# A two-layer graph network on one core: layer 1's three edge stages become one pass

## The edit

The new function layer1_edges takes the place of the score, maximum and sum stages. The 220 groups pass through a ring of 20 slots. One gather per tile brings key, value and a flag (516 floats) into the slot. TensorE makes key plus relation in PSUM from two matmuls for each tile (a one-hot of the relation against the relations, the identity against the gathered keys), fetches the queries, and also turns the one-hots of the destination to the layout that the sum wants. ScalarE copies queries and one-hots out of PSUM; VectorE multiplies and reduces. For each batch of 10 groups (80 rows of 128) a chain of 31 VectorE steps with small matmuls between finds the maximum of each destination; where a destination goes on from the batch before, the sums kept so far are rescaled. The weights come from one exponential per batch, ScalarE scales all the values of a group (eight activations) 15 steps after its scores, and the sums follow one step later. Before it, layer 0's node stage writes keys and values to one table only, a flag column, and the rows x, which layer 1's node stage loads again with the values. The tables of slot values, keys and values by themselves are gone.

```diff
                     sp.wait_ge(s.kv_kept, (c + 1) * CW)
-                    sp.dma_start(t.key_dram[bass.ds(c * CW * P, CW * P), :].rearrange("(w p) m -> p w m", p=P), keys[:, :, :]).then_inc(s.k_out, 16)
-                    sp.dma_start(t.val_dram[bass.ds(c * CW * P, CW * P), :].rearrange("(w p) m -> p w m", p=P),
-                                 t.val[:, bass.ds(c * CW, CW), :]).then_inc(s.v_out, 16)
                     both = t.both_dram[bass.ds(c * CW * P, CW * P), :].rearrange("(w p) m -> p w m", p=P)
                     sp.dma_start(both[:, :, 0:D], keys[:, :, :]).then_inc(s.k_out, 16)
-                    sp.dma_start(both[:, :, D:D + VROW], t.val[:, bass.ds(c * CW, CW), :]).then_inc(s.v_out, 16)
+                    sp.dma_start(both[:, :, D:2 * D], vals[:, :, :]).then_inc(s.v_out, 16)
+                    sp.wait_ge(s.normed, (c + 1) * CW)
+                    sp.dma_start(t.x_dram[bass.ds(c * CW * P, CW * P), :].rearrange("(w p) m -> p w m", p=P),
+                                 t.x[:, bass.ds(c * CW, CW), :]).then_inc(s.x_out, 16)
...
+                sp.wait_ge(s.flagged, CH)
+                sp.dma_start(t.both_dram[:, 2 * D:KVROW].rearrange("(w p) m -> p w m", p=P), t.flag[:, :, :]).then_inc(s.v_out, 16)
...
+                    wait_count(pool, s.summed, g - RING + 1)
+                    pool.sem_inc(s.turn, 1)
+                    for q in range(TPG):
+                        pool.indirect_dma_start(kv[:, b, q, 0:KVROW], None, t.both_dram,
+                                                bass.IndirectOffsetOnAxis(ap=at[:, b // BATCH, b % BATCH * TPG + q:b % BATCH * TPG + q + 1],
+                                                                          axis=0)).then_inc(t.kv_in[b], 16)
...
+                def queries(r, b):
+                    g, h = RING * r + b, b % SL
+                    win = pe.value_load(t.dst_win[0:1, bass.ds(g, 1)], min_val=0, max_val=NW - 1)
+                    query = t.table[:, bass.ds(win, 1), 0:D].rearrange("p a m -> p (a m)")
+                    pe.wait_ge(s.hots, g + 1)
+                    wait_count(pe, s.query_kept, g - 1)
+                    for q in range(TPG):
+                        last = mm(ps_q[b % 2][:, q, :], hot_t[:, h, q * P:(q + 1) * P], query, start=True, stop=True)
+                    last.then_inc(s.query_ready, 1)
+
+                def keys(r, b):
+                    g, h = RING * r + b, b % SL
+                    pe.wait_ge(s.hots, g + 1)
+                    wait_count(pe, s.multiplied, g - 1)
+                    pe.wait_ge(t.kv_in[b], 16 * TPG * (r + 1))
+                    for q in range(TPG):
+                        mm(ps_k[b % 2][:, q, :], hot_r[:, h, q * P:(q + 1) * P], rel4[:, :, :].rearrange("p h f -> p (h f)"), start=True, stop=False)
+                        last = mm(ps_k[b % 2][:, q, :], t.ident[:, :], kv[:, b, q, 0:D], start=False, stop=True)
+                    last.then_inc(s.keys_ready, 1)
+                    wait_count(pe, s.hot_kept, g)
+                    for q in range(TPG):
+                        last = turn(ps_h[:, q, :], hot_t[:, h, q * P:(q + 1) * P], t.ident[:, :])
+                    last.then_inc(s.turned, 1)
+
+                def sums(r, b, lag):
+                    g, slot = RING * r + b - lag, (b - lag) % RING
+                    pe.wait_ge(s.scaled, g + 1)
+                    wait_count(pe, s.kept, g - 1)
+                    for q in range(TPG):
+                        last = mm(ps_s[slot % 2][:, 0:SLOTW - D], kv[:, slot, q, 0:P], kv[:, slot, q, D:SLOTW], start=q == 0, stop=q == TPG - 1)
+                    last.then_inc(s.summed, 1)
+
+                def step(r, b):
+                    if live(r, b, 0):
+                        keys(r, b)
+                    if live(r, b, SUM_LAG):
+                        sums(r, b, SUM_LAG)
+                    if live(r, b, -1):
+                        queries(r if b < RING - 1 else r + 1, (b + 1) % RING)
+                    at0 = chain_of(r, b, 0)
+                    if at0:
+                        k = at0[0]
+                        pe.wait_ge(s.chain, CHAIN * k + 2)
+                        wait_count(pe, s.factored, k)
+                        turn(ps_c[0:ROWS, 0:P], masked[:, :, :].rearrange("p h n -> p (h n)"), t.ident[:, :])
+                        turn(ps_c[0:ROWS, P:2 * P], key4[:, :, :].rearrange("p h n -> p (h n)"), t.ident[:, :]).then_inc(s.rows_turned, 1)
+                    at1 = chain_of(r, b, 1)
+                    if at1:
+                        k = at1[0]
+                        pe.wait_ge(s.chain, CHAIN * k + 6)
+                        pe.wait_ge(s.keys_kept, k + 1)
+                        one = t.ident[0:ROWS, 0:ROWS]
+                        mm(ps_c[0:1, 0:ROWS], top[:, 0:1], one, start=True, stop=True)
+                        mm(ps_c[0:1, ROWS:2 * ROWS], top[:, P - 1:P], one, start=True, stop=True)
+                        mm(ps_c[0:1, 2 * ROWS:3 * ROWS], key_row[:, 0:1], one, start=True, stop=True)
+                        mm(ps_c[0:1, 3 * ROWS:4 * ROWS], key_row[:, P - 1:P], one, start=True, stop=True).then_inc(s.ends_out, 1)
+                    at2 = chain_of(r, b, 2)
+                    if at2:
+                        k = at2[0]
+                        pe.wait_ge(s.chain, CHAIN * k + 21)
+                        for side in range(2):
+                            mm(ps_c[0:ROWS, 320 + side:321 + side], carry[:, side, :, :].rearrange("p h n -> p (h n)"), t.ones[0:1, 0:1],
+                               start=True, stop=True)
+                        mm(ps_c[:, 324:324 + HEADS], lane_row[:, :], down[:, :], start=True, stop=True).then_inc(s.carried, 1)
+                    at3 = chain_of(r, b, 3)
+                    if at3:
+                        k = at3[0]
+                        pe.wait_ge(s.chain, CHAIN * k + 28)
+                        turn(ps_c[:, 400:400 + ROWS], top[:, :], t.ident[0:ROWS, 0:ROWS]).then_inc(s.maxed, 1)
+                queries(0, 0)
...
+                def scale(r, b, lag):
+                    slot = (b - lag) % RING
+                    act.wait_ge(s.weighed, 2 * r + (b - lag) // BATCH + 1)
+                    for q in range(TPG):
+                        for h in range(HEADS):
+                            v = kv[:, slot, q, D + h * HD:D + (h + 1) * HD]
+                            last = nc.scalar.activation(v, v, ACT.Copy, scale=kv[:, slot, q, WT + h:WT + h + 1])
+                    last.then_inc(s.scaled, 1)
+
+                def keep_query(r, b):
+                    g = RING * r + b
+                    act.wait_ge(s.query_ready, g + 1)
+                    wait_count(act, s.scored, g - 1)
+                    nc.scalar.activation(prod[:, b % 2, :, :], ps_q[b % 2][:, :, :], ACT.Copy).then_inc(s.query_kept, 1)
...
+                        act.wait_ge(s.turned, RING * r + b + 1)
+                        nc.scalar.activation(kv[:, b, :, 0:P], ps_h[:, :, :], ACT.Copy).then_inc(s.hot_kept, 1)
...
+                    at4 = chain_of(r, b, 4)
+                    if at4:
+                        k, _, slot = at4
+                        act.wait_ge(s.chain, CHAIN * k + 29)
+                        nc.scalar.activation(kv[:, slot:slot + BATCH, :, WT:SLOTW].rearrange("p g q h -> p (g q) h"),
+                                             shifted[:, :, :].rearrange("p h n -> p n h"), ACT.Exp, scale=float(HD) ** -0.5).then_inc(s.weighed, 1)
...
+                def one_hots(r, b):
+                    g, h = RING * r + b, b % SL
+                    dve.wait_ge(wide_in[h], 32 * (RING // SL * r + b // SL + 1))
+                    wait_count(dve, s.turned, g - SL + 1)
+                    ts(hot_t[:, h, :], wide[:, h, 0, :], t.win_lane[:, bass.ds(g, 1)], None, ALU.is_equal)
+                    ts(hot_r[:, h, :], wide[0:RELS, h, 1, :], t.lane[0:RELS, 0:1], None, ALU.is_equal).then_inc(s.hots, 1)
+
+                def multiply(r, b):
+                    dve.wait_ge(s.keys_ready, RING * r + b + 1)
+                    dve.wait_ge(s.query_kept, RING * r + b + 1)
+                    tt(prod[:, b % 2, :, :], prod[:, b % 2, :, :], ps_k[b % 2][:, :, :], ALU.mult).then_inc(s.multiplied, 1)
+
+                def reduce(r, b):
+                    n = b % BATCH * TPG
+                    dve.wait_ge(s.multiplied, RING * r + b + 1)
+                    v.tensor_reduce(score[:, b // BATCH, :, n:n + TPG].rearrange("p h q -> p q h"),
+                                    prod[:, b % 2, :, :].rearrange("p q (h f) -> p q h f", h=HEADS), AX.X, ALU.add).then_inc(s.scored, 1)
+
+                def add_group(r, b, lag):
+                    g, slot = RING * r + b - lag, (b - lag) % RING
+                    win = dve.value_load(t.dst_win[0:1, bass.ds(g, 1)], min_val=0, max_val=NW - 1)
+                    sums = t.acc[:, bass.ds(win, 1), 0:SLOTW - D].rearrange("p a f -> p (a f)")
+                    dve.wait_ge(s.summed, g + 1)
+                    wait_count(dve, s.kept, g)
```

(174 more changed lines are left out.)

506 lines of the change are left out of this document (145 added, 361 removed).

## What the kernel has to compute

```python
enh = node_features + 0.1 * query_emb[None, :]
Q = (enh @ Wq + bq).reshape(N, H, D)      # H = 4 heads, D = 64
K = (enh @ Wk + bk).reshape(N, H, D)
V = (enh @ Wv + bv).reshape(N, H, D)
rel = rel_w[edge_relations]               # 64 relations
mod_k = K[src] + 0.2 * rel[:, None, :]
scores = jnp.einsum('ehd,ehd->eh', Q[dst], mod_k) / D ** 0.5
seg_max = jax.ops.segment_max(scores, dst, num_segments=N)
ex = jnp.exp(scores - seg_max[dst])
denom = jax.ops.segment_sum(ex, dst, num_segments=N)
w = ex / denom[dst]
agg = jax.ops.segment_sum(w[:, :, None] * V[src], dst, num_segments=N)
deg = jax.ops.segment_sum(jnp.ones((src.shape[0],), jnp.float32), dst, num_segments=N)
msgs = jnp.where(deg[:, None, None] > 0, agg, V)
out = msgs.reshape(N, H * D) @ Wo + bo
```

## The kernel as it stood

| | before |
|---|---|
| median of 3 runs (lowest to highest) | 2343.52 us (2338.2 to 2345.08) |
| the profiled execution, its time | 2340.54 us |
| its span in the profile | 2338.8 us |
| mean granted TensorE clock | 0.818 |
| busy: TensorE matmul / weight load | 1720.2 us (74%) / 1170.4 us (50%) |
| busy: VectorE / ScalarE / GpSimd | 1675.2 us (72%) / 1423.1 us (61%) / 1432.7 us (61%) |
| moved by DMA | 386.30 MB, mean 165 GB/s |

### One profiled run, no edit

How to read it: one execution, slowest core, us unless ns; L and a number is a source line. 1 busy time by engine, 2 the same in 40 slices (tenths; PEclk the granted TensorE clock), 3 DMA queues, 4 the chain that set the end, 5 groups by cost and what they waited for, 6 DMA issues and landing times. The chain is left out here.

```text
span 2338.8 us, 53348 instructions
## 1 busy us (share of the span) xinstructions
PE 1720.2 (74%) x7086; PEld 1170.4 (50%) x7087; DVE 1675.2 (72%) x5176; ACT 1423.1 (61%) x7547; POOL 1432.7 (61%) x1993
## 2 busy tenths in 40 slices
PE   7689887878887639996967778777774066666686
PEld 5567665666666426664424445444542044444443
DVE  1994487777776549999407777777776478888667
ACT  2123587776776539994217877877874068788610
POOL 1000377777777759994017777777772088888672
PEclk8667899888888869998977877777675589999855
DMA  3033356555556349993349898889993056566601
GB/s 98 6 116 143 98 172 166 153 156 151 152 149 148 87 118 270 270 268 108 127 132 267 263 266 257 265 266 259 264 251 96 3 175 178 174 182 182 119 11 44
DMA packets 405939, 386.30 MB, mean 165 GB/s; under 512 B 104368, under 2 KB 364974, under 8 KB 405766
## 3 DMA queue, kind: packets, MB, share of 16 engines
q1 hardware_dynamic: 346054, 216.70, 35.2%
q0 software_dynamic: 59840, 169.14, 22.4%
HBM read 271.70 MB, written 120.64 MB: 168 GB/s over the span
## 5 line engine op out<-in xcount | busy, mean ns | idle before, releaser
L656 POOL DMA_INDIRECT rows_by_src<-layer_edges_row,layer_edges_at x440 | 433.2, 985 | 223.4 <-issue 221.9
L1125 ACT ACTIVATE layer_scores_prod<-layer_scores_prod 128x64 f32<-128x64 f32 x1760 | 423.3, 242 | 137.0 <-DVE layer_scores_prod L1095 135.2
L1051 PE MATMUL layer_scores_ps_q<-all_table,layer_scores_hot 128*128 x880 | 352.1, 540 | 151.9 <-DVE layer_scores_hot_r L1078 150.5
L1038 POOL DMA_INDIRECT layer_scores_key<-keys,layer_scores_at x220 | 208.7, 949 | 195.9 <-DVE layer_scores_at L1082 129.2
L1125 ACT ACTIVATION_READ_ACCUMULATOR layer_scores_prod<-layer_scores_prod (+1 forms) x1760 | 328.4, 187 | 0.0
L614 PE MATMUL layer_edges_ps_f<-all_table,layer_edges_hot 128*128 x880 | 282.1, 448 | 51.9 <-ACT layer_edges_row L641 49.9
L1397 PE MATMUL layer_sum_ps<-layer_sum_rhs,layer_sum_hot 128*128 128x261 f32 x880 | 228.4, 400 | 122.4 <-POOL layer_sum_rhs L1320 89.7
L1051 PEld LDWEIGHTS layer_scores_ps_q<-all_table,layer_scores_hot 128*128 128x128 f32 x880 | 205.6, 258 | 202.8 <-issue 169.9
L746 PE MATMUL layer_sum_ps<-layer_sum_rhs,layer_sum_hot 128*128 128x260 f32 x880 | 221.4, 410 | 57.2 <-POOL layer_sum_rhs L714 57.1
L1397 PEld LDWEIGHTS layer_sum_ps<-layer_sum_rhs,layer_sum_hot 128*128 128x128 f32 x880 | 157.9, 192 | 192.7 <-issue 172.7
L1038 POOL DMA_INDIRECT layer_scores_both<-keys_and_values,layer_scores_at x220 | 209.1, 950 | 67.0 <-issue 66.4
(11 more groups left out here) (275 smaller groups left out, 3285.3 us busy)
## 6 DMA issues: line engine op xcount, KB each, us to landing
layer_sum_rin<-rows_by_src SPq DMA_DIRECT2D x220, 264.0 KB, 3.1
values_by_slot<-layer_scores_both SPq DMA_DIRECT2D x110, 260.0 KB
layer_sum_vin<-values_by_slot SPq DMA_DIRECT2D x110, 260.0 KB, 2.7
layer_edges_wide<-edge_rows SPq DMA_DIRECT2D x220, 128.0 KB
layer_scores_wide<-edge_rows SPq DMA_DIRECT2D x220, 128.0 KB
rows_by_src<-prepare_neutral SPq DMA_DIRECT2D x50, 264.0 KB
rows_by_src<-layer_edges_row,layer_edges_at POOLq DMA_INDIRECT x440
all_edge<-edge_records SPq DMA_DIRECT2D x220, 8.0 KB
```

Source lines behind the costliest of these rows:

```text
L656: pool.indirect_dma_start(t.rows_dram, bass.IndirectOffsetOnAxis(ap=at[:, b, q:q + 1], axis=0), row[:, b, q, :], None, bounds_check=NROWS - 1,
L1038: pool.indirect_dma_start(gathered(b, q), None, t.key_dram if b % 2 == 0 else t.both_dram, bass.IndirectOffsetOnAxis(ap=at[:, b, q:q + 1], ...
L1051: nc.tensor.matmul(ps_q[b % BANKS][:, q, :], hot[:, b, q * P:(q + 1) * P], t.table[:, bass.ds(win, 1), 0:D].rearrange("p a m -> p (a m)"), ...
L1125: last = nc.scalar.activation(terms, terms, ACT.Copy, accum_out=t.score[:, bass.ds(g * TPG + q, 1), h])
```

## Forecast, written ahead of the run

TensorE was to bound the pass: 3.9 us records, 0.3 transposes, 0.15 chain matmuls, 0.25 waits, 4.6 us for each of 220 groups, 1012 us, plus 30 filling and draining: 1042 against 988. Forecast 2395 us, range 2270 to 2530.

## On the chip

The edit cost 5.5% of the run time.

The kernel after takes 2465.76 us (median of 4 runs, 2462.03 to 2492.78) against 2342.12 us before (4 runs). The ratio is 1.0554, with a 95% interval from 1.0477 to 1.063, so it is slower. The profiled execution took 2466.19 us, its span is 2464.4 us.

The account below looks back on a forecast made before the run.

Parts of the forecast that it names:

- TensorE would set the pace: In the merged pass TensorE, at 4.6 us a group, was to be the limit; ScalarE 3.7 and VectorE 3.4 fit below.
- Sixteen float32 records: Eight float32 matmuls a group on TensorE, two records each, were priced at 0.245 us back to back, 3.9 us.
- Transposes 0.3 us: The two transposes a group on TensorE were estimated at 0.3 us.
- Chain matmuls and waits: Per group, the batch chain's small matmuls were put at 0.15 us, TensorE's waits for VectorE's chain at 0.25.
- 30 us of filling and draining: Filling and draining the pass, the last groups at ScalarE's pace, was to add about 30 us to 1012.
- A few us more at the stage ends: Flag column and reloads of x and values were to add a few us at stage ends, against two barriers less.
- The strongest way to the other side: Records at 0.22 us and a wholly hidden chain: group 4.1 us, pass 930, kernel 2285; faster had chance 0.27.
- A clock near full: With TensorE nearly always busy, clock near full, not the score stage's 0.74; at 0.9 the pass takes 100 us more.

## Afterwards

### Why the prediction failed on the size

The main cause of the slowdown is on TensorE, which sets the pace of the merged pass. There relation matmuls with weights of 64 rows alternate with matmuls of 128 rows, and at each change the next weights are not loaded ahead of their matmul. Four changes a group cost 0.77 us. With the relation's weights padded to 128 rows by zeros, and nothing else changed (the padded kernel), a group fell from 4.48 to 3.71 us and the kernel from 2465.76 to 2292.13 us, which is below the 2339.46 us of the kernel before beside it. These 174 us are more than the whole slowdown of 124 us. With both relation matmuls of a group put ahead of its two key matmuls, so with two changes instead of four, 0.38 us a group was left and the kernel took 2391.47 us.

The Trainium skill, TensorEngine Tiling, section Key Properties, says that changing the tiling mode, and not just the tile, drains TensorE. Its section Available Configurations lists tiles of 64 rows as 2x row tiling, beside those of 128 rows as no row tiling. The cost at each change between 64 and 128 rows, 0.19 us here, fits that. Whether these matmuls count as two tiling modes, and whether TensorE drains at the change, no trace here shows: they show the load that starts late.

Point by point:

- *TensorE would set the pace, ScalarE (3.7 us a group) and VectorE (3.4 us) fitting below it.* Right: TensorE was busy 97% of the middle of the pass, ScalarE 59% and VectorE 58%. Both took 2.9 us of each 4.94. ScalarE's part was put too high because 0.333 us is the mean length of one scaling, and scalings overlap: 877 of them took 229.9 us in the sum stage before, 0.262 each.
- *Sixteen float32 records (two for each matmul) at 0.245 us, 3.9 us.* This step failed, in two ways that partly cancel. It had one price for every record. With all weights alike, the 16 records took 3.71 - 0.22 = 3.49 us, 0.218 each, so the price was 0.43 us a group too high. And the sum had no term for the change between 64 and 128 rows of weights, 0.77 us. Together the records took 4.26 us, 0.34 more than forecast.
- *Transposes 0.3 us.* They took 0.22 (from the start of the first to that of the sums).
- *Chain matmuls and waits 0.15 + 0.25 us.* A group took 4.94 us on average against 4.48 without chain work, so the chain, its waits and the lower clock cost 0.46. The size was nearly right. With the chain spread over one step more the kernel took 2413.76 us, 52 us less.
- *4.6 us a group, 30 us of filling and draining, 1042 us in all.* It was 4.94 us and 1125 us: of the 83 us missing, (4.94 - 4.6) x 220 = 75 come from the group and the rest from filling, draining and the rounding of the stretches.
- *A few us more at the stage ends, against two barriers less.* The stages before the pass took 12 us less and layer 1's nodes as long as before. That 12 us gain was not forecast, and no run takes it apart.
- *The strongest way to the other side: records at 0.22 us, the chain wholly hidden, 4.1 us a group, 2285 us.* The padded kernel ends close to that: 0.218 us, 4.20 us a group on average (between the first and the last batch's opening, as the 4.94) and 2292 us. It differs from the kernel after only in the rows of the relation's weights. But only the record's price came as told. The forecast's own terms make 16 x 0.22 + 0.3 = 3.8 us, and 4.0 with the chain's 0.15, not 4.1, and the chain did not hide: it, its waits and the clock cost 4.20 - 3.71 = 0.49 us. That the totals agree is in part luck.
- *A clock near full instead of 0.74.* Right: 0.97 in the middle of the pass, with TensorE busy 97% of it.

The time was 2466 us, within the range of 2270 to 2530, and slower as forecast. But the change was 124 us, more than twice the 52 forecast. The right sign was luck: it came from a price too high. With 3.49 us for the records and the other terms as they were, a group would have been put at 4.19 us, the pass at 952 and the kernel at about 2307, an estimate on the wrong side of 2343.52.

Both errors left signs in the trace of the kernel before. Its sum stage works in bursts of eight records with TensorE idle between them; from the second record of a burst on they start 0.219 to 0.225 us apart, while the busy time of a burst, 2.00/8 = 0.25 us a record, holds the slower first one and the tail of the last. Its score stage already has relation weights of 64 rows behind query weights of 128, and their load starts with the matmul, at 1500.20 both. There the type changes too (bf16 behind float32), so those lines don't tell the two apart.

```profile
1987.68 2.00 PE L1397 MATMUL layer_sum_ps<-layer_sum_rhs,layer_sum_hot 128*128 128x261 f32 x8 [0.82 <-POOL layer_sum_rhs L1320]
1500.20 0.50 PE L1056 MATMUL layer_scores_ps_r<-layer_scores_rel,layer_scores_hot_r 64*128 64x64 bf16 x6
1500.20 0.34 PEld L1056 LDWEIGHTS layer_scores_ps_r<-layer_scores_rel,layer_scores_hot_r 64*128 64x128 bf16 x6 [0.65 <-issue]
```

### What to carry to other kernels

Where TensorE sets the pace, count the changes of row count before small-row matmuls are put between full ones: here each took 0.19 us, nearly as much as a float32 record of 256 columns (0.216), and rows of zeros up to 128 took it away at no cost that the trace shows. Where padding isn't possible, put matmuls of equal row count side by side; that gave back half of it here. Only changes between 64 and 128 rows in float32 were tried; the chain's matmuls, with weights of 80 rows and of 1, keep a few changes a batch in the padded kernel too, and no run prices them. In a timeline, a weight load that starts with its matmul, after idle time put down to issue, beside loads that start ahead of theirs, is the sign of it.

### What the runs showed that was not expected

- Matmuls with 64 rows of weights are no faster than with 128. With the relation matmuls side by side, their records of 256 columns start 0.216 us apart once under way, as those with 128 rows do; in the kernel after a pair of them took 0.62 to 0.63 us between matmuls of 128 rows, against 0.43 us padded. The Trainium skill, TensorE: Matmul & The Clock Gate, section LDWEIGHTS (loading the stationary operand), says of the load that its time goes by the columns and not by the contraction rows. The traces agree: the relation's weight loads took 186 ns each with 64 rows and 192 ns with 128, on average.
- The 16 float32 records of a group, of 256 or 264 columns, stream in 0.218 us each back to back, where busy time divided by records gave 0.26 us in the sum stage before, which TensorE did not limit. The busy time of short bursts holds the start and tail of each burst, and is a price too high for a full engine.
- Moving key plus relation back to VectorE and padding the rows end within 14 us of each other (2305.81 and 2292.13 us), at two different limits: VectorE waits under 7 of 800 us for other engines in the first, and TensorE is busy 95% of the time in the second.
